# Attention and FFN block: q and k in two fp32r parts, even heads in the lower and odd heads in the upper rows of the array

### What does this kernel compute?

```python
# x: (4, 1024, 256); 16 heads of 16; FFN 256 -> 1024 -> 256 with int8 weights and scales
q, k, v = (proj(wq), proj(wk), proj(wv))            # (b, 16, t, 16)
q, k = apply_rope(q, k, sin, cos)                   # on half of each head
att = softmax(einsum('bhqd,bhkd->bhqk', q, k) * (1 / sqrt(HD)))
y = einsum('bhqk,bhkd->bhqd', att, v)               # -> (b, t, 256)
x = layernorm(x + y @ wo.T)
fuse = silu((x @ w_gate) * s_gate) * ((x @ w_up) * s_up)
x = layernorm(x + (fuse @ w_down) * s_down)
```

### What does the change do?

Two parts of fp32r instead of three of bf16: three terms of 16 rows (48) instead of six (96), two rows for the maximum instead of three. The stack now holds even heads in rows 0 to 49 and odd heads in rows 64 to 113; so a score matmul uses 48 or 50 rows of one half of the array. In each step the four maximum matmuls, two of an even head's block and two of an odd head's, stand together behind the second score matmul and alternate between the halves. The bf16 middle part, with its copies on ScalarE and subtractions on VectorE, is gone from phase 1, and the split of the maxima has two steps instead of four. Each load and each store of the maxima's rows is split into two halves.

```diff
-    PARTS = 3
-    TERMS_Q, TERMS_K = (0, 0, 1, 0, 2, 1), (0, 1, 0, 2, 0, 1)
+    PARTS = 2
+    TERMS_Q, TERMS_K = (0, 0, 1), (0, 1, 0)
+    ROWS = 64
+    HALVES = P // ROWS
+    HPH = G // HALVES
-        q_stack = [sb(f"q_stack{p}", [SHIFT, QC, G, CH], bf16) for p in range(2)]
-        k_stack = [sb(f"k_stack{p}", [SHIFT, G, T], bf16) for p in range(2)]
+        q_stack = [sb(f"q_stack{p}", [P, QC, HPH, CH], fp32r) for p in range(2)]
+        k_stack = [sb(f"k_stack{p}", [P, HPH, T], fp32r) for p in range(2)]
...
+            def max_rows(r):
+
+                h, half = divmod(r % G, HALVES)
+                return slice(half * ROWS, half * ROWS + STACK), h
+
             def max_scores(i, r, half):
...
-                qc, h, qt = rg // MPC, (rg % MPC) // TPC, rg % TPC
+                qc, qt = rg // MPC, (rg % MPC) // G
+                at, h = max_rows(r)
                 if half == 0:
                     pe.wait_ge(mscore_free[r % 2], MPG * i + r // 2)
                 ins = nc.tensor.matmul(mscore[r % 2][:, half * NB:(half + 1) * NB],
-                                       q_stack[p][0:STACK, qc, h, qt * P:(qt + 1) * P],
-                                       k_stack[p][0:STACK, h, half * NB:(half + 1) * NB],
+                                       q_stack[p][at, qc, h, qt * P:(qt + 1) * P],
+                                       k_stack[p][at, h, half * NB:(half + 1) * NB],
                                        start=True, stop=True)
...
-                nc.tensor.matmul(score_bank(rt, h, last), k_stack[p][0:SHIFT, h, kt * P:(kt + 1) * P],
-                                 q_stack[p][0:SHIFT, qc, h, :],
+                hh, half = divmod(h, HALVES)
+                at = slice(half * ROWS, half * ROWS + SHIFT)
+                nc.tensor.matmul(score_bank(rt, h, last), k_stack[p][at, hh, kt * P:(kt + 1) * P],
+                                 q_stack[p][at, qc, hh, :],
                                  start=True, stop=True).then_inc(score_full, 1)
...
-                    for h, halves in enumerate((((0, 0),), ((0, 1), (1, 0)), ((1, 1),), ())):
+                    for h, halves in enumerate(((), ((0, 0), (1, 0), (0, 1), (1, 1)), (), ())):
                         if behind:
                             scores(t + 1, j + 1, h, last)
                         if ahead:
                             for u, half in halves:
                                 max_scores(i, r + u, half)
...
     # phase 1, ScalarE
-                    def middle(a):
-                        act.wait_ge(rest_done[a], START + n + 1)
-                        nc.scalar.activation(parts[:, a, 1, :], rest[:, a, :], ACT.Copy).then_inc(mid_done[a], 1)
...
     # phase 1, VectorE
-                    def take_rest(a):
+                    def low_plain(side):
+                        a = 2 * side + 1
                         dve.wait_ge(hi_done[a], n + 1)
...
+                        nc.vector.tensor_tensor(parts[:, a, 1, :], p1_bank[4 * side + 2],
+                                                parts[:, a, 0, :].bitcast(fp32), ALU.subtract).then_inc(lo_done[a], 1)
```

More of the change, by code:

```diff
@@ L61, in build_attention_ffn_block @@
     ATTN0_STEP, X1T0_STEP = 22, 28
-    q_parts = nc.dram_tensor("q_parts", [BATCH * C, PARTS, T], bf16).ap()
-    k_parts = nc.dram_tensor("k_parts", [BATCH * C, PARTS, T], bf16).ap()
+    q_parts = nc.dram_tensor("q_parts", [BATCH * C, PARTS, T], fp32).ap()
+    k_parts = nc.dram_tensor("k_parts", [BATCH * C, PARTS, T], fp32).ap()
     y_raw = nc.dram_tensor("y_raw", [BATCH * C, T], fp32).ap()
@@ L94, in build_attention_ffn_block @@
         ident_f = sb("ident_f", [P, P], fp32)
-        ident_b = sb("ident_b", [P, P], bf16)
         with ExitStack() as late:
@@ L111, in build_attention_ffn_block @@
         mx = sb("mx", [P, 2, MPC], fp32)
-        mx_rest = sb("mx_rest", [P, MPC], fp32)
-        mx_parts = sb("mx_parts", [P, P], bf16)
-        mx_rows = sb("mx_rows", [PARTS * MPC, P], bf16)
+        mx_parts = sb("mx_parts", [P, P], fp32r)
+        mx_rows = sb("mx_rows", [PARTS * MPC, P], fp32)
         o_sb = sb("o_sb", [P, 2, CH], fp32)
@@ L128, in build_attention_ffn_block @@
             roped = sb_in(p1, "roped", [P, 2, CH], fp32)
-            rest = sb_in(p1, "rest", [P, 4, CH], fp32)
-            parts = sb_in(p1, "parts", [P, 4, PARTS, CH], bf16)
+            parts = sb_in(p1, "parts", [P, 4, PARTS, CH], fp32r)
         sums_sb = sb("sums_sb", [P, BATCH, NH * T // P], fp32)
@@ L171, in build_attention_ffn_block @@
         p1_bank = [bank[b % 4] for b in range(8)]
-        first_mx_t = bank[4 + 2 * ((FIRST_T + 1) % 2)].bitcast(bf16)
-        mx_part = [mx_parts[:, k * MPC:(k + 1) * MPC] for k in range(PARTS)]
+        first_mx_t = bank[4 + 2 * ((FIRST_T + 1) % 2)]
+        mx_part = [mx_parts[:, 0:PARTS * MPC].rearrange("p (half a m) -> p half a m", half=HALVES, a=PARTS)[:, :, k, :]
+                   for k in range(PARTS)]
         down_ps = ps[:, 0:2 * NB]
@@ L193, in build_attention_ffn_block @@
         hi_done = [sem(f"hi_done{a}") for a in range(4)]
-        rest_done = [sem(f"rest_done{a}") for a in range(4)]
-        mid_done = [sem(f"mid_done{a}") for a in range(4)]
         lo_done = [sem(f"lo_done{a}") for a in range(4)]
-        proj_read[2], proj_read[6] = rest_done[1], rest_done[3]
+        proj_read[2], proj_read[6] = lo_done[1], lo_done[3]
         v_copied = [proj_read[3], proj_read[7]]
@@ L204, in build_attention_ffn_block @@
         q_loaded = [[sem(f"q_loaded{p}_{qc}") for qc in range(QC)] for p in range(2)]
-        ones_done = sem("ones_done")
+        k_ones = [sem(f"k_ones{p}") for p in range(2)]
+        v_ones_done = [sem(f"v_ones_done{p}") for p in range(2)]
         v_ready = sem("v_ready")
@@ L238, in build_attention_ffn_block @@
         START = 1
-        from_start = [*proj_read[:2], *proj_read[4:6], *v_copied, *rest_done, *lo_done, *rope_added, *parts_stored,
+        from_start = [*proj_read[:2], *proj_read[4:6], *v_copied, *lo_done, *rope_added, *parts_stored,
                       score_full, pv_done, pv_free, *o_stored, *silu_done,
@@ L243, in build_attention_ffn_block @@
         PARTS_STORE = 16
-        STACK_LOAD = 16 * NT
-        SHIFT_LOAD = 16
+        STACK_LOAD = 16 * NT * HALVES
+        SHIFT_LOAD = 16 * HALVES
         O_STORE = 16 * (G + 1)
@@ L283, in load_k @@
             def load_k(g, p, terms=range(NT)):
-                k_rows = k_parts[ds(g * G * HD, G * HD), :, :].rearrange("(h d) part t -> d part h t", d=HD)
+                k_rows = k_parts[ds(g * G * HD, G * HD), :, :]\
+                    .rearrange("(h half d) part t -> half d part h t", d=HD, half=HALVES)
+                sp.wait_ge(k_ones[p], 1)
                 for n in terms:
-                    sp.dma_start(k_stack[p][n * HD:(n + 1) * HD, :, :], k_rows[:, TERMS_K[n], :, :])\
-                      .then_inc(k_loaded[p], 16)
+                    for half in range(HALVES):
+                        at = half * ROWS + n * HD
+                        sp.dma_start(k_stack[p][at:at + HD, :, :].bitcast(fp32), k_rows[half, :, TERMS_K[n], :, :])\
+                          .then_inc(k_loaded[p], 16)
             def load_q(g, p, qc, terms=range(NT)):
                 q_rows = q_parts[ds(g * G * HD, G * HD), :, qc * CH:(qc + 1) * CH]\
-                    .rearrange("(h d) part t -> d part h t", d=HD)
+                    .rearrange("(h half d) part t -> half d part h t", d=HD, half=HALVES)
                 for n in terms:
-                    sp.dma_start(q_stack[p][n * HD:(n + 1) * HD, qc, :, :], q_rows[:, TERMS_Q[n], :, :])\
-                      .then_inc(q_loaded[p][qc], 16)
+                    for half in range(HALVES):
+                        at = half * ROWS + n * HD
+                        sp.dma_start(q_stack[p][at:at + HD, qc, :, :].bitcast(fp32), q_rows[half, :, TERMS_Q[n], :, :])\
+                          .then_inc(q_loaded[p][qc], 16)
             def load_shift(c, rc):
@@ L299, in load_shift @@
                 sp.wait_ge(mx_copied, c + 1)
-                sp.dma_start(q_stack[p][STACK:SHIFT, qc, :, :].rearrange("a h q -> a (h q)"), mx_rows[:, :])\
-                  .then_inc(shift_loaded, 16)
+                for half in range(HALVES):
+                    at = half * ROWS + STACK
+                    sp.dma_start(q_stack[p][at:at + PARTS, qc, :, :].bitcast(fp32).rearrange("a h q -> a (h q)"),
+                                 mx_rows[half * MPC:(half + 1) * MPC, :]).then_inc(shift_loaded, 16)
             def phase1(i, last, load_first=False):
@@ L325, in phase1 @@
                         sp.wait_ge(lo_done[a], START + n + 1)
-                        sp.dma_start(rows, parts[:, a, :, :]).then_inc(parts_stored[a], 16)
+                        sp.dma_start(rows, parts[:, a, :, :].bitcast(fp32)).then_inc(parts_stored[a], 16)
             with sp.Fori(0, BATCH - 2) as i:
@@ L468, in transpose_max @@
                 pe.wait_ge(mx_copied, c)
```

(69 more changed lines are left out.)

### What does the profiler show before the change?

The page is one execution under the profiler, slowest core; times in us unless marked ns, Lnnn a source line. Parts: engine busy times, 40 slices in busy tenths (PEclk is TensorE's granted clock), DMA queues, the critical chain, the costliest instruction groups (busy, mean ns, idle before and its releaser), DMA issues.

```text
span 1138.4 us, 19676 instructions
## 1 busy us (share of the span) xinstructions
PE 1076.0 (95%) x5888; PEld 476.7 (42%) x5888; DVE 857.1 (75%) x1091; ACT 725.2 (64%) x1309; POOL 240.4 (21%) x185
## 2 busy tenths in 40 slices
PE   7989899989999999998998999899999999999996
PEld 6867222222222222222222222222223388878885
DVE  6569688868878887886887788688785257778776
ACT  5544677767767776776776777677777843344442
POOL 5865500000000000000000000000000265566643
PEclk9989899989999998998999999899999999999999
DMA  7572412133022121303303030330320322212111
GB/s 236 185 204 98 97 34 36 37 47 47 20 47 50 24 46 29 47 19 60 51 21 47 19 47 19 61 52 19 54 68 7 83 81 75 73 54 72 41 37 37
DMA packets 61521, 67.82 MB, mean 60 GB/s; under 512 B 11312, under 2 KB 46768, under 8 KB 61488
## 3 DMA queue, kind: packets, MB, share of 16 engines
q1 hardware_dynamic: 57248, 63.22, 24.6%
q10 hardware_dynamic: 4240, 4.19, 1.1%
HBM read 45.49 MB, written 21.50 MB: 59 GB/s over the span
## 4 chain that ended last, share of the span: by engine, by line
PE 70%; DVE 7%; issue 6%; DMA 5%; POOL 5%; ACT 4%; SPq 2%; ACTq 0%; DVEq 0%; POOLq 0%
PE ps L496 21%; PE ps L564 20%; PE ps L459 18%; DMA k_stack<-k_parts 4%; PE ps L655 4%; PE ps L531 2%; POOL f_lo L1304 2%; SPq L286 2%; DVE out_sb L1074 1%; DVE fused L1109 1%; PE ps L695 1%; ACT probs L767 1%; POOL y_n L1294 1%; ACT silu L863 1%; PE ps L588 1%
## 5 line engine op out<-in xcount | busy, mean ns | idle before, releaser
L939 DVE TENSOR_REDUCE mx<-ps 128x1 f32<-128x1024 f32 x512 | 608.1, 1219 | 157.4 <-PE ps L459 157.3
L767 ACT ACTIVATE probs<-ps 128x512 f32<-128x512 f32 x1024 | 556.7, 596 | 210.5 <-PE ps L496 209.4
L496 PE MATMUL ps<-q_stack,k_stack 99*128 99x512 bf16 x1024 | 398.8, 393 | 27.4 <-DMA k_stack<-k_parts 23.6
L459 PE MATMUL ps<-k_stack,q_stack 96*128 96x512 bf16 x1024 | 355.0, 389 | 5.4 <-issue 4.3
L496 PEld LDWEIGHTS ps<-q_stack,k_stack 99*128 99x128 bf16 x1024 | 99.5, 98 | 445.4 <-ACT probs L767 363.2
L564 PE MATMUL ps<-probs,v_ones 128*32 128x512 f32 x2048 | 278.7, 617 | 0.0
L1208 POOL COPY v_ones<-v_all 128x512 f32 (+1 forms) x16 | 9.8, 615 | 666.2 <-PE ps L564 666.2
L459 PEld LDWEIGHTS ps<-k_stack,q_stack 96*128 96x128 bf16 x1024 | 100.0, 99 | 77.1 <-issue 17.0
L1304 POOL TENSOR_TENSOR f_lo<-fused,f_hi 128x512 fp32r<-128x512 f32 x64 | 84.9, 1329 | 72.3 <-ACT f_hi L868 71.7
L868 ACT ACTIVATE f_hi<-fused 128x512 fp32r<-128x512 f32 x64 | 40.4, 632 | 77.2 <-DVE fused L1109 77.2
L1109 DVE SCALAR_TENSOR_TENSOR fused<-ps,su_sb,silu 128x512 f32<-128x512 f32 x64 | 47.3, 748 | 47.6 <-ACT silu L863 37.7
(11 more groups left out here) (89 smaller groups left out, 864.7 us busy)
## 6 DMA issues: line engine op xcount, KB each, us to landing
k_stack<-k_parts SPq DMA_DIRECT2D x96, 128.0 KB, 4.3
q_stack<-q_parts SPq DMA_DIRECT2D x192, 64.0 KB, 3.9
q_parts<-parts SPq DMA_DIRECT2D x16, 384.0 KB, 2.6
k_parts<-parts SPq DMA_DIRECT2D x16, 384.0 KB, 2.7
x_raw<-x_cols SPq DMA_DIRECT2D x8, 512.0 KB, 4.5
y_raw<-o_sb SPq DMA_DIRECT2D x128, 32.0 KB
y_in<-y_raw SPq DMA_DIRECT2D x16, 256.0 KB
r_in<-row_rinv SPq DMA_DIRECT2D x16, 256.0 KB
```

The lines of the kernel that those rows point to most:

```text
L459: ins = nc.tensor.matmul(mscore[r % 2][:, half * NB:(half + 1) * NB], q_stack[p][0:STACK, qc, h, qt * P:(qt + 1) * P], k_stack[p][0:STACK, ...
L496: nc.tensor.matmul(score_bank(rt, h, last), k_stack[p][0:SHIFT, h, kt * P:(kt + 1) * P], q_stack[p][0:SHIFT, qc, h, :], start=True, stop=T ...
L767: nc.scalar.activation(probs[:, rt % 2, h, :], score_bank(rt, h, last), ACT.Exp, scale=SCALE)\
L939: nc.vector.tensor_reduce(out=mx[:, (r // MPC) % 2, r % MPC:r % MPC + 1], in_=mscore[r % 2], axis=AX.X, op=ALU.max).then_inc(mscore_free[r ...
```

### How long did it take before?

| what | value |
|---|---|
| median of 3 runs | 1133.63 us (1131.19 to 1142.39) |
| span of the profiled execution | 1138.4 us |
| PE busy | 1076.0 us (95%) |
| DVE busy | 857.1 us (75%) |
| ACT busy | 725.2 us (64%) |
| row maxima on DVE (L939) | 512 of 1219 ns, 608.1 us busy, 157.4 us idle before them |
| exponentials on ACT (L767) | 1024 of 596 ns, 556.7 us busy, 210.5 us idle before them |
| score matmuls (L496), maximum matmuls (L459) | 1024 of 393 ns, 1024 of 389 ns |
| weight loads of L496 (bf16) | 98 ns each, 445.4 us idle before them, 363.2 of it released by ACT (L767) |
| matmuls with v (L564) | 2048 records of 617 ns, 278.7 us busy |
| chain that ended last | PE 70%, DVE 7%, DMA 5%, POOL 5%, ACT 4% |

### Faster or slower?

New time over old: 1.076, so slower.

The changed kernel took 1234.69 us (median of 4 runs, 1222.50 to 1247.98) against 1133.55 us: a ratio of 1.076, 95% interval 1.069 to 1.084. Two of its four runs, at a lower mean clock, took 1245 and 1248 us, and the ratio leaves them out. The profiled execution spans 1220.3 us, 81.9 us more than before.

What follows compares the result with a forecast made beforehand. Phase 2 was held by a TensorE-ScalarE ring at 2.89 us a step; the change's loop of reductions adds 40 to 100 us, phase 1 returns 5 to 10. Sum given: about 45 us slower, 1178 us, range 1138 to 1235 us.

Steps and rivals of the forecast that it cites:

- the sum: Whole kernel: 40 to 100 us more in phase 2, 5 to 10 us back in phase 1, about 45 us slower.
- the pairs would shorten nothing on the path: Phase 2: running scores or maxima side by side in two array halves shortens work mostly not on the ring; no size.
- a ring: Phase 2: TensorE and ScalarE hold each other, from one first score to the next, 2.89 us a step.
- a loop: Phase 2 maxima: both reductions end before either buffer is complete; 3.05 to 3.3 us a step against 2.89, 40 to 100 us.
- the slower weight load: Phase 2 loop: fp32r weight loads (188 ns), with the matmul ahead, add 0 to 0.2 us.
- The size of the step's loss: Phase 2: 3.05 to 3.3 us a step against 2.89, over about 244 steps with maxima, 40 to 100 us more.
- the opposite risk: TensorE gets a lower granted clock, which would cost far more; no size or chance of its own given.
- new gaps in TensorE's work: TensorE, now with real gaps, might get a lower granted clock; no size given.
- Phase 1: Phase 1: its middle part goes on three engines, TensorE is busy 33 to 36 of every 40 us; 5 to 10 us back.

### Why the prediction held, and where its reasons did not

The forecast was 1178 us, in a range of 1138 to 1235 us. The median of 1234.7 us lies 0.3 us inside that range, and two of the four executions lie above it; the profiled one lost 89 us (1222.5 against 1133.6), twice the 45 us of the forecast. The direction came out right, but by another path than was said, and that the time fell within the range was in part luck: the clock wasn't in the sum, and phase 1 had the wrong sign. The sum itself doesn't follow from its terms either: 40 to 100 us less 5 to 10 us has its middle near 62 us, not at 45, and no reason for the lower figure is given.

The main cause is the type: fp32r where TensorE had bf16. With the same halves, rows and order in bf16 and each load made twice, so that as many bytes move as in the change and as before it (96 transfers of 128 KB for k in both pages), the kernel took 1157.3 us, against 1222.5 us for the change where it was profiled and 1133.6 us before: 65 of the 89 us. With single loads in bf16 it took 1101.6 us. The regular step was 2.88 us in both bf16 runs and 3.09 us in fp32r.

**That the pairs would shorten nothing on the path: right.** The prediction said that phase 2 is held by a ring: first score, two exponentials, fourth score, product with v, next first score. With bf16 halves the pairs run side by side and the step is still 2.88 us, as with full rows and no pairs. The gain of 3% of that run, in bf16 with single loads, came with the halved bytes: the waits for k are gone and the clock hardly falls. With the bytes put back it took 1.019 times the time before.

**What makes the step longer: wrong.** The prediction put the loss on a loop: four maximum matmuls together, so that both reductions end before either buffer is complete, 3.05 to 3.3 us. With the maxima spread over the step again, in fp32r, the step at 2.4 GHz stayed at 3.09 us (the run as a whole took 1359.4 us, since 624 us of its phase 2 were at 1.2 GHz). The loop is real where the matmuls run one after the other: the order alone, on the kernel before, gave 3.05 us a step and 1170.9 us. But side by side in bf16 it needs 2.85 us, and in fp32r it hides behind the ring. The prediction had the slower weight load, 0.1 us, in its sum, but put it once on the loop; it stands twice on the ring. The first score reaches ScalarE after 0.53 us (0.43 before), and the product with v follows the fourth score's weight load after 0.43 us (0.32). The loads took 195 ns in fp32r, 92 ns in bf16 of the same rows, 98 ns in bf16 of 99 rows. The Trainium skill's page "TensorE: Matmul & The Clock Gate", section "Weight-path perf modes — Fast Weight Load (FWL) and DoubleRow", says that the fast load is on for 128 weights of a type that isn't FP32, and gives about twofold for it; this case's loads agree, 195 against 92 ns.

**The size of the step's loss: near, for another reason.** About 0.21 us in each of 255 steps is 54 us, 45 of it in the 214 steps that ran wholly at 2.4 GHz; those with a transpose of the maxima, now fp32, mostly take 3.36 against 2.94 us, which is some 3 us more in all. The prediction had 40 to 100 us for the loop; 57 lies in its lower half, but it isn't the loop's.

**The clock: named, not priced.** The prediction called a lower granted clock the opposite risk and left it out of the sum. It came: 143 us of phase 2 at 1.2 GHz against 48. At 4.55 us a step instead of 3.09, 143 us lose 46 us; before, with 5.39 us instead of 2.89, 48 us lose some 22. That is about 24 us of the 82 between the profiled executions. The reason given, new gaps in TensorE's work, isn't what the traces show. The gaps at which the clock falls, the waits for k, were there before (8 against 7); what grew is the time at 1.2 GHz behind them. With an eighth of k loaded per group, the fp32r kernel kept 2.4 GHz for 640 us on end and took 1176.1 us, with 52 us of phase 2 still at 1.2 GHz. How long the clock stays low goes with the type: 7 to 10 us behind each wait in bf16 with all the bytes, 7 to 48 us in fp32r. It also varies where nobody waits for k: at the start of phase 2 it stayed low for 3 us in the changed kernel, 27 with an eighth of k, and 174 with the maxima spread over the step. An idle wait isn't needed: with the waits filled by single fp32r matmuls of 48 rows the clock fell all the same, and in groups without a wait too.

**Phase 1: wrong.** 5 to 10 us were to come back; 5.5 us were lost. Where maxima and projections alternate, six projection matmuls take 1.58 us instead of 1.38, and two maximum matmuls 0.66 instead of 0.45. The first holds in bf16 halves too (1.60 us), so it comes with the half-array tiles; the second is partly fp32r (0.54 us in bf16). The Trainium skill's page "TensorEngine Tiling (Array Packing)", section "Key Properties", says that a change of tiling mode drains TensorE; the longer turn in both types agrees, without proving it.

The parts, 54 and 3 us for the steps, 24 for the clock and 5.5 for phase 1, less 4 us of waits for k (19.6 against 23.6 us in the pages), are estimates from these rows and come to some 82 us, as between the profiled executions. What in the fp32r kernel keeps the clock low stays open: the number of rows alone doesn't, since the bf16 halves have the same, but type and data were not told apart.

### What carries over to other kernels?

Follow the ring before pairing matmuls: if each waits for another engine's result, two at a time shorten nothing, and every added tenth of a microsecond of a weight load that can't be hidden counts as often as it stands on the ring. Fewer bytes of a load that TensorE waits for can be worth more than its matmuls, because the clock also fell at those waits. When a change makes TensorE's work thinner, look at the granted clock by stretch first: the same step took 3.09 or 4.55 us.

### What was not expected of the hardware?

With the maxima spread again (1372.0 us in the profiled execution), TensorE was busy for all of 180 us by its records and yet the granted clock stayed at 1.2 GHz; a full TensorE row is no sign of a full clock. In the same run the second score, on the upper half, started together with the first (467.85, two matmuls), before a maximum matmul on the lower half (468.18) that stands between them in the program: the halves did not keep the program's order between each other. So what is said of the kernel before, that TensorE runs its instructions in program order, did not hold between the halves here. A wait for another engine was still kept: in the bf16 halves the third maximum matmul, on the lower half, started only at 501.60, with the second, on the upper half, which had waited 0.40 us for VectorE.
